# Pacing the opening zero matmuls by semaphores, splitting a LoRA operand in two, and moving one small DVE stage of a fused four-layer kernel

**Profiler page.** The page is one execution under the profiler, slowest core; times in us unless marked ns, Lnnn a source line. Parts: engine busy times, 40 slices in busy tenths (PEclk is TensorE's granted clock), DMA queues, the critical chain, the costliest instruction groups (busy, mean ns, idle before and its releaser), DMA issues.

```text
span 291.9 us, 4999 instructions
## 1 busy us (share of the span) xinstructions
PE 279.8 (96%) x1365; PEld 214.6 (74%) x1365; DVE 228.1 (78%) x357; ACT 171.3 (59%) x300; POOL 190.3 (65%) x159
## 2 busy tenths in 40 slices
PE   7979999999999999999999999999999999999995
PEld 2435567888767877788778878787888878888762
DVE  1757957989969797879798787979797979875565
ACT  2227487755595577665775569366855776455212
POOL 1313365666889945994599639983799459935802
PEclk9978999999999999999999999999999999999999
DMA  7999560060213222151206131603232230012012
GB/s 222 225 297 394 171 145 1 6 157 0 74 36 93 71 94 89 31 133 73 81 29 162 38 108 36 152 10 108 72 89 72 82 98 0 0 75 72 0 72 74
DMA packets 15687, 27.32 MB, mean 94 GB/s; under 512 B 4676, under 2 KB 9284, under 8 KB 15414
## 3 DMA queue, kind: packets, MB, share of 16 engines
q1 hardware_dynamic: 14804, 26.82, 31.8%
q10 hardware_dynamic: 866, 0.29, 0.4%
HBM read 19.23 MB, written 4.19 MB: 80 GB/s over the span
## 4 chain that ended last, share of the span: by engine, by line
PE 78%; DVE 8%; issue 5%; ACT 4%; DMA 3%; ACTq 1%; DVEq 0%
PE rb L334 9%; PE rb L336 9%; PE rb L335 9%; PE ob L334 8%; PE ob L335 8%; PE ob L336 8%; PE xb L334 4%; PE xb L335 4%; PE xb L336 4%; PE tb L491 3%; DMA cb<-cb_dram 3%; PE tb L457 2%; PE tb L486 2%; DVE lb L1017 2%; PE xb L406 1%
## 5 line engine op out<-in xcount | busy, mean ns | idle before, releaser
L1046 DVE SCALAR_TENSOR_TENSOR hid_lo<-rb,hid_hi 128x512 fp32r<-128x512 f32 x64 | 43.9, 685 | 31.3 <-ACT hid_hi L738 30.9
L738 ACT ACTIVATE hid_hi<-rb 128x512 fp32r<-128x512 f32 x64 | 38.0, 594 | 45.2 <-PE rb L336 44.7
L1227 POOL TENSOR_TENSOR wo_lo<-w_sum,wo_hi 128x512 fp32r<-128x512 f32 x32 | 41.0, 1303 | 30.9 <-ACT wo_hi L745 30.9
L1227 POOL TENSOR_TENSOR wi_lo<-w_sum,wi_hi 128x512 fp32r<-128x512 f32 x32 | 42.1, 1338 | 28.6 <-ACT wi_hi L745 28.5
L334 PE MATMUL ob<-hid_hi,wo_hi 128*128 128x512 f32 x128 | 52.0, 406 | 0.4
L334 PE MATMUL rb<-x_hi,wi_hi 128*128 128x512 f32 x128 | 50.9, 398 | 0.0
L335 PE MATMUL ob<-hid_lo,wo_hi 128*128 128x512 f32 x128 | 50.2, 392 | 0.0
L336 PE MATMUL ob<-hid_hi,wo_lo 128*128 128x512 f32 x128 | 50.0, 391 | 0.0
L336 PE MATMUL rb<-x_hi,wi_lo 128*128 128x512 f32 x128 | 49.9, 390 | 0.0
L335 PE MATMUL rb<-x_lo,wi_hi 128*128 128x512 f32 x128 | 49.9, 390 | 0.0
L334 PEld LDWEIGHTS ob<-hid_hi,wo_hi 128*128 128x128 f32 x128 | 24.1, 188 | 6.6 <-issue 2.0
(11 more groups left out here) (169 smaller groups left out, 563.5 us busy)
## 6 DMA issues: line engine op xcount, KB each, us to landing
scratch<-xT_dram SPq DMA_DIRECT2D x8, 512.0 KB, 9.4
xn<-xn_dram SPq DMA_DIRECT2D x8, 512.0 KB, 5.4
out_dram<-scratch SPq DMA_DIRECT2D x7, 512.0 KB, 2.6
x_next<-x SPq DMA_DIRECT2D x14, 224.0 KB, 2.5
la_raw<-la_expert_dram SPq DMA_DIRECT2D x8, 320.0 KB, 4.0
lb_raw<-lb_expert_dram SPq DMA_DIRECT2D x8, 320.0 KB, 4.8
wc_raw<-wc_dram SPq DMA_DIRECT2D x8, 256.0 KB, 2.6
wi<-wi_dram SPq DMA_DIRECT2D x1, 1024.0 KB, 13.4
```

The costliest lines, as they stand in the source:

```text
L738: act.activation(hid_hi[:, k % 2, :], rb[k % 2][:, :], ACT.Relu).then_inc(s["hid_hi_done"], 1)
L1046: v.scalar_tensor_tensor(out=hid_lo[:, k % 2, :], in0=rb[k % 2][:, :], scalar=0.0, in1=hid_hi[:, k % 2, :].bitcast(F32), op0=ALU.max, op1= ...
L1227: pool.tensor_tensor(wfold(FOLDS[i], "lo"), w_sum[:, i % WS, :], wfold(FOLDS[i], "hi").bitcast(F32), ALU.subtract).then_inc(s["w_lo_done"], 1)
```

**Timings so far.**

| what | value |
|---|---|
| median of 3 runs | 291.16 us (290.58 to 291.64) |
| the profiled execution's own time | 293.73 us |
| its span in the profile | 291.9 us |
| PE busy | 279.8 us (96%) |
| DVE busy | 228.1 us (78%) |
| POOL busy | 190.3 us (65%) |
| ACT busy | 171.3 us (59%) |
| chain that ended last | PE 78%, DVE 8%, issue 5%, ACT 4%, DMA 3% |

**Reference program.**

```python
x = x + masked_softmax_pooling(x, W1, b1, v, type_id) / count        # per row: prefix, postfix or all-but-self
x = x + x @ W[cat_id] + bias[cat_id]                                 # a weight chosen per row
x = x + relu(x @ wi_eff.T) @ wo_eff.T                                # 256 -> 1024 -> 256
#   wi_eff = wi + 2 * (common_b @ common_a + expert_b @ expert_a)    # LoRA of rank 16 + 16, expert chosen per row
#   wo_eff = wo + 2 * (the same with its own four factors)
x = x + zX * lap_x(x) + zY * lap_y(x) + zR * x * (1 - x)             # neighbours along features and tokens
```

**Change tried.** Four things are altered. (1) The zero matmuls at the start go from 18 to 16; those after the first scores go from 12 in a row to 3, then 5 after the first scan, then 6 after the second scan. (2) POOL waits for the first row maxima before it computes the low part of the first `h`. (3) The second LoRA part does lb first and then the first half of la; the other half of la is a third part, done later in the step by ACT and DVE and awaited only by the fold of the third wo piece. (4) In step 1 DVE does `spread_in(1)` ahead of `add_w` 6 and 7, and ACT does `spread_coef(1)` and `spread_e` ahead of `split_w` 6 and 7.

```diff
-        LORA = [(slice(0, D), slice(0, F)), (slice(D, D + F), slice(F, F + D))]
+        LORA = [[("la", slice(0, D)), ("lb", slice(0, F))],
+                [("lb", slice(F, F + D)), ("la", slice(D, D + F // 2))],
+                [("la", slice(D + F // 2, D + F))]]
+        NLORA = 5
+        def lora_count(n, g):
+            return NLORA * n + 2 * g
...
             def load_lora(n):
-                need(sp, s["lora_done"], 4 * n)
+                need(sp, s["lora_done"], NLORA * n)
...
             def fold(n, f):
                 if i in (0, 2):
-                    pe.wait_ge(s["lora_done"], 4 * n + i + 2)
+                    pe.wait_ge(s["lora_done"], lora_count(n, i // 2) + 2)
+                elif i == 6:
+                    pe.wait_ge(s["lora_done"], lora_count(n, 2) + 1)
...
-            keep_warm(18)
+            keep_warm(16)
             pe.wait_ge(s["ld_w1"], 16)
             project(0)
             keep_warm(3)
             score_rows(0)
             score(0)
-            keep_warm(12)
+            keep_warm(3)
+            pe.wait_ge(s["srow_step"], 1)
+            keep_warm(5)
+            pe.wait_ge(s["srow_step"], 2)
+            keep_warm(6)
             logits(0)
...
         # ScalarE
             def round_lora(n, g):
-                need(act, s["fold_mm"], NFOLD * n - 2 + 2 * g)
+                need(act, s["fold_mm"], NFOLD * n - (0 if g else 2))
...
             round_lora(0, 1)
+            round_lora(0, 2)
...
+                if isinstance(b, int) and b == 1:
+                    spread_coef(1)
+                    spread_e(n)
                 split_w(b, 6)
                 split_w(b, 7)
...
-                if isinstance(b, int) and b == 1:
-                    spread_coef(1)
-                    spread_e(n)
...
                 round_lora(n, 1)
                 relu_hidden(b, 4)
+                round_lora(n, 2)
                 split_w(n, 0)
...
         # VectorE
             split_lora(0, 1)
+            split_lora(0, 2)
...
+                if second:
+                    spread_in(1)
                 add_w(b, 6)
                 add_w(b, 7)
...
-                if second:
-                    spread_in(1)
                 split_hidden(b, 2)
...
                 add_w(n, 2)
                 add_w(n, 3)
+                split_lora(n, 2)
...
         # GpSimd
             pool.wait_ge(s["sel_f_done"], 4)
+            pool.wait_ge(s["rowmax_done"], 1)
             split_h(0)
```

More of the change, by code:

```diff
@@ L728, in round_lora @@
                     act.wait_ge(s["ld_lora"], 2 * 16 * (n + 1))
-                need(act, s["fold_mm"], NFOLD * n - 2 + 2 * g)
-                for i, cols in enumerate(LORA[g]):
-                    part, raw = ((la, la_raw), (lb, lb_raw))[i]
+                need(act, s["fold_mm"], NFOLD * n - (0 if g else 2))
+                for name, cols in LORA[g]:
+                    part, raw, i = (la, la_raw, 0) if name == "la" else (lb, lb_raw, 1)
                     act.activation(part[:, cols], raw[:, cols], ACT.Copy,
@@ L1010, in finish_x1, with split_lora @@
                                            op1=ALU.add).then_inc(s["x1_done"], 1)
[L1012 to L1016, removed]
+            def split_lora(n, g, places=(0, 1)):
+                for at, (name, cols) in enumerate(LORA[g]):
+                    if at not in places:
+                        continue
+                    part, raw, i = (la, la_raw, 0) if name == "la" else (lb, lb_raw, 1)
+                    v.wait_ge(s["lora_hi_done"], lora_count(n, g) + at + 1)
                     v.scalar_tensor_tensor(out=part[:, cols], in0=raw[:, cols], scalar=cf[:, CF_LO + i:CF_LO + i + 1],
```

**Estimate beforehand.** PE, busy 96% of the span and carrying most of the chain, was taken as the bound. LoRA 4, opening 1.7 and spread input 0.3 sum to 6.0 us, from 291.2 to 285.2 us; range 282.6 to 288.8.

**After the run.** Run time went up by 5.5%.

The changed kernel took 308.2 us (median of 4 runs, 307.11 to 309.52), the kernel before 291.4 us beside it: a ratio of 1.0549, 95% interval 1.0506 to 1.0593. It is slower by 16.8 us; the forecast was 285.2 us. The profiled execution took 307.11 us, with a span of 305.3 us.

A forecast was written before the change was run, and what follows sets the result against it.

The forecast's parts named there:

- holds the next loads of LoRA and xn back by 2 to 3 us: Later half of la, each row: with its place ahead of x1's second half, cuts LoRA gain from 4.5 to 4 us.
- strongest way to the other side: Later la half delays x1 in six rows, early clock fall cancels the opening's gain: 293.9 us; slower 0.06.
- The LoRA wait: PE's idle before the wo fold, rows 2 to 7: DVE through about 1.2 us sooner, 4 us gained.
- The opening: Kernel start: shorter DVE maximum, zero matmuls almost to the logits, clock staying up; 1.7 us gained.
- the maximum: DVE maximum in the opening: without POOL's h_lo beside it, about 0.7 us instead of 1.50.
- the slow projection: Opening projection on PE at 2.87 us where it took 1.94; clock expected to stay up after the change.
- the spread input: Earlier spread input removes part of the 1.07 us before the carry sums, ACT gives some back: 0.3 us.

**Why the prediction was wrong.**

**The main cause.** The change put the last piece of each row's LoRA split later in the step, and the LoRA loads of the row after next wait until all pieces are split. The load of that row's xn (the input row of the first layer) stands behind them in the same queue. It came about 4.6 us later in the step, ScalarE waited 21.9 us for it over the run (3.6 us in step 3), and the work queued behind that wait kept TensorE idle (2.33 us in step 3): the last hidden block, the last sum of the row's output on DVE (`finish_out`) and the low part of x2, the third layer's input. From row 3 to row 7 the rows came 33.87 us apart instead of 31.04. With only the order of the two loads swapped, the changed kernel took 292.73 us beside 292.53 of the kernel before: with xn early the loss is gone, although the LoRA loads stayed late. With the LoRA and xn loads held back in the kernel before, by more than the change does, and no change to LoRA, it took 314.47 us beside 292.76, so late loads are enough by themselves. With xn alone held back there, it took only 295.55 us beside 292.53: no LoRA load stood just ahead of xn, which was rounded 4.1 us after its issue in step 3 instead of 5.5, and ScalarE waited 1.57 us for it.

**The step that failed.** The prediction said that the other half of la "holds the next loads of LoRA and xn back by 2 to 3 us", and charged that, together with DVE's extra work, 0.5 us in all. It saw the path and never asked what waits at its end, and the delay itself measured 4.6 us. The trace before had the answer: in step 3 xn was issued at 154.26 us and rounded at 160.41, with a median landing of xn at 5.4 us. That leaves about 0.75 us of slack. Behind it, the low part of x2 was ready 0.47 us before its matmuls, and hardly any of that was slack: where TensorE did wait for the low part, the matmul came 0.44 to 0.49 us after its end. A delay of 4.6 us cannot hide in that. Its strongest way to the other side went by x1 and the clock at the start and reached only 293.9 us; the range ended at 288.8.

**The LoRA wait.** It was taken to be worth 0.75 us in each of six rows, 4 us net, with DVE through 1.2 us sooner. DVE needed 2.75 us for lb and half of la in the changed kernel's step 3, against 3.06 for the whole before: only 0.31 us less, as lb took 1.87 us instead of 0.68. With xn loaded first, the matmuls of the fold in step 3 did come sooner, by 0.51 us, but the transposes and layer 1 took 0.61 us more; the last piece (1.45 us on DVE) stood ahead of the second half of x1. With that piece moved behind x1 those two went back to their times before, and the next row's hidden matmuls then came 0.43 us after TensorE was free, held by the low part of x2. The rows stayed 30.97 us apart, against 31.04. So the fold's wait was not the only limit: a second chain through DVE and GpSimd is hardly shorter than TensorE's work, and closes in as soon as TensorE is sped up.

On that second chain, in the run with the last piece moved behind x1, `finish_out` (two SBUF inputs) ended 1.08 us after the end of h_lo, GpSimd's low part of xn (163.42 against 162.34), though it ran beside it from 160.24; `quadratic`, the DVE sum ahead of it, of the same form and size, took 1.28 us in step 3 of the kernel before. The Trainium skill, SBUF — State Buffer, section "SBUF: two separate sides", says that a DVE operation with two SBUF inputs and a GpSimd operation that reads SBUF take a shared port in turn, each for a whole instruction. The trace agrees: 3.18 us is about h_lo's remaining 2.1 us and then 1.08.

**The opening.** In the changed kernel's trace it went as forecast: the maximum took 0.69 us, the logits followed without idle and the second projection ran in 1.94 us instead of 2.87. But the slow projection was no lasting trait of the old opening. Two other traces have that opening unchanged: the kernel before with xn alone, and with all three loads, held back later in the loop. TensorE idles there 1.26 and 1.45 us before the first logits, and the second projection still takes 1.94 us:

```profile
20.21 1.94 PE L346 MATMUL rb<-scratch,w 128*64 128x512 f32 x8
...
20.34 1.94 PE L346 MATMUL rb<-scratch,w 128*64 128x512 f32 x8
```

The granted clock from 17 to 22 us is 1.00 in both, where the trace read for the forecast has 0.58. The gain, forecast as 1.7 us, did not last either. In four traces with the new opening the first hidden matmul starts at 36.85, 37.38, 37.91 and 38.95 us; in three with the old one at 37.22, 37.62 and 39.50. The means are 37.8 and 38.1, and the trace read for the forecast was the slowest of the three. The new opening waits for the transfer of x ahead of the third projection in all four of its traces (0.41 to 2.21 us), the old one in none of its three. With LoRA put back in two parts, the opening and the spread input together gave a ratio of 0.9973 (0.9933 to 1.0013): no gain that can be told from none.

**The spread input.** 0.3 us was forecast. With LoRA in two parts the transposes of rows 1 and 2, on either side of the place that was changed, are 32.97 us apart, against 32.99 before: nothing by itself, in one trace of each.

**What to carry to other kernels.**

Before moving the event that releases a buffer, list every load that stands behind the wait in the same queue, and compare for each the time from issue to first use with its landing time: here 0.75 us of slack met a delay of 4.6 us, and the kernel lost 16.8 us. A wait that the chain shows is worth at most the slack of the next-shorter chain; read that from the producer that ends just before the same matmul, since it does not show in the list of waits, and count off the time that passes from its end to the matmul when TensorE does wait (0.44 to 0.49 us here). And an opening timed in one trace is one sample where transfers set it.

**What was not expected of the hardware.**

Idle time of much the same length cost clock in some rows and not in others. In the changed kernel TensorE (PE) waited 2.14 us before the hidden matmuls at 106.08, and the next ones came up to 0.43 us apart instead of 0.23: nine of them took 3.72 us, against 2.18 behind the wait of 2.33 us at 175.12, where all came at full pace. About 1.5 us were lost. Two timeline lines of each place on PE, and the stretches' windows (busy time of PE, PEld, DVE, ACT and POOL, then the granted clock, DMA share and GB/s):

```profile
106.08 0.51 PE L341 MATMUL rb<-x_hi,wi_hi 128*128 128x512 f32 x1 [2.14 <-DVE x_lo L1048]
...
107.24 0.63 PE L341 MATMUL rb<-x_hi,wi_hi 128*128 128x512 f32 x1
...
175.12 0.49 PE L341 MATMUL rb<-x_hi,wi_hi 128*128 128x512 f32 x1 [2.33 <-DVE x_lo L1048]
...
175.92 0.39 PE L341 MATMUL rb<-x_hi,wi_hi 128*128 128x512 f32 x1
```

```profile
105.90:109.80 3.90, 3.72 (x9) 2.91 (x10) 2.27 (x4) 2.54 (x6) 2.52 (x2) 0.57 0.32 113
109.80:114.00 4.20, 4.04 (x26) 3.02 (x26) 3.95 (x6) 2.14 (x4) 0.00 (x0) 0.99 0.29 91
```

The granted clock of 0.57 is the lower of the two levels, 1.2 GHz, for most of that stretch. The same happened behind a wait of 2.05 us at 208.68 (0.55), but not behind one of 2.06 us at 141.10 (1.00 from 141 to 145 us). So about 3 us of the 16.8, an estimate from these two stretches, are the clock's, which fell behind the idle time that the late xn made.
